# Graph attention over 128 graphs: h of the first two graphs made by VectorE, and the output's weights rounded ahead of the first scores

## The diff under test

GpSimd makes only the roots of graphs 0 and 1, counted on a semaphore of their own, and VectorE makes their h from mean and root. ScalarE rounds the output's weights in step -1 ahead of its h, and VectorE subtracts in step -1 ahead of the rest of h; both did so at the end of step 0.

```diff
--- before.py
+++ after.py
@@ -10,6 +10,8 @@
 AX_X = mybir.AxisListType.X
 
 HEADS = 12
+
+H_BY_DVE = 2
 
 PAIR = 2
 RING = 4
@@ -147,6 +149,7 @@
         s_blank = sem("s_blank")
         s_constants = sem("s_constants")
         s_small = sem("s_small")
+        s_first_root = sem("s_first_root")
         s_h = sem("s_h")
         s_x_bo = sem("s_x_bo")
         s_attn = sem("s_attn")
@@ -313,6 +316,15 @@
 
         @block.gpsimd
         def _(pool):
+            def first_root(graph):
+                place = graph % RING
+                pool.wait_ge(s_stats, graph + 1)
+                nc.gpsimd.tensor_tensor(var_eps[:, place, :], mean_var[:, place, 1:2], eps_column[:],
+                                        ALU.add).then_inc(s_first_root, 1)
+                pool.wait_ge(s_first_root, 2 * graph + 1)
+                nc.gpsimd.tensor_tensor(rstd[:, place, :], var_eps[:, place, :], minus_half[:],
+                                        ALU.pow).then_inc(s_first_root, 1)
+
             def scale_of_h(graph):
                 place = graph % RING
                 pool.wait_ge(s_stats, graph + 1)
@@ -323,12 +335,15 @@
 
             def root_of_h(graph):
                 place = graph % RING
-                pool.wait_ge(s_small, 3 * graph + 2)
+                pool.wait_ge(s_small, 3 * (graph - H_BY_DVE) + 2)
                 nc.gpsimd.tensor_tensor(rstd[:, place, :], var_eps[:, place, :], minus_half[:],
                                         ALU.pow).then_inc(s_small, 1)
 
             def make_h(graph):
-                pool.wait_ge(s_small, 3 * graph + 3)
+                pool.wait_ge(s_small, 3 * (graph - H_BY_DVE) + 3)
+                if graph == H_BY_DVE:
+
+                    pool.wait_ge(s_h, graph)
 
                 wait(pool, s_h_t, graph - 1)
                 nc.gpsimd.tensor_scalar(h_rows[:, graph % 2, :], x_in[:, graph % X_RING, :],
@@ -390,7 +405,9 @@
                                     fill=1.0, base=0, pattern=[[-1, 128]],
                                     channel_multiplier=1).then_inc(s_constants, 1)
             pool.wait_ge(s_constants, 4)
-            for graph in range(4):
+            for graph in range(H_BY_DVE):
+                first_root(graph)
+            for graph in range(H_BY_DVE, 4):
                 scale_of_h(graph)
                 root_of_h(graph)
                 make_h(graph)
@@ -780,6 +797,8 @@
                     round_o(s - 5)
                 if there(s + 1):
                     copy_v(s)
+                if s == -1:
+                    round_weight("o", 0)
                 if s % 2 and there(s - 4):
                     round_o(s - 4)
                 if there(s + 4):
@@ -817,8 +836,6 @@
             copy_qk(-2, 2)
             for s in range(-1, graphs - 2):
                 step(s)
-                if s == 0:
-                    round_weight("o", 0)
             finish()
 
 
@@ -979,6 +996,8 @@
                 if there(s + 7):
                     statistics(s + 7)
                     mean(s + 7)
+                if s == -1:
+                    rest_of_weight("o", 0)
                 if s % 2 and there(s - 5):
                     rest_of_o(s - 5)
                     rest_of_o(s - 4)
@@ -1001,12 +1020,20 @@
                 if there(s - 1):
                     turn_squares(s - 1)
 
+            def make_first_h(graph):
+                dve.wait_ge(s_first_root, 2 * graph + 2)
+                nc.vector.tensor_scalar(h_rows[:, graph % 2, :], x_in[:, graph % X_RING, :],
+                                        mean_var[:, graph % RING, 0:1], rstd[:, graph % RING, :],
+                                        ALU.subtract, ALU.mult).then_inc(s_h, 1)
+
             def first_statistics(graph):
                 statistics(graph)
                 mean(graph)
 
-            first_statistics(0)
-            first_statistics(1)
+            for graph in range(H_BY_DVE):
+                first_statistics(graph)
+            for graph in range(H_BY_DVE):
+                make_first_h(graph)
             rest_of_h(-4)
             rest_of_weight("q", 0)
             rest_of_h(-3)
@@ -1022,8 +1049,6 @@
             first_statistics(5)
             for s in range(-1, graphs - 2):
                 step(s)
-                if s == 0:
-                    rest_of_weight("o", 0)
             finish()
```

## What the kernel has to compute

```python
# x: (128, 128, 384), adj: (128, 128, 128), 12 heads of 32, float32
h = maximum(layernorm(x, eps=1e-5), 0.0)
q = (h @ Wq.T).reshape(B, N, 12, 32)
k = (h @ Wk.T).reshape(B, N, 12, 32)
v = (h @ Wv.T + bv).reshape(B, N, 12, 32)
a = einsum('bnhd,bmhd->bhnm', q, k) * 384 ** -0.5 + adj[:, None, :, :]
a = where(all(a == 0, axis=-1)[..., None], -inf, a)
a = nan_to_num(softmax(a, axis=-1))
o = einsum('bhnm,bmhd->bnhd', a, v).reshape(B, N, 384)
out = x + o @ Wo.T + bo
```

## Where the time went without the edit

| | before |
|---|---|
| median of 3 runs | 1111.08 us (1110.67 to 1111.21) |
| the profiled execution's own time | 1112.16 us |
| its span in the profile | 1110.4 us |
| TensorE (PE) busy | 1089.8 us (98%) |
| VectorE (DVE) busy | 1053.7 us (95%) |
| ScalarE (ACT) busy | 886.8 us (80%) |
| GpSimd (POOL) busy | 825.5 us (74%) |
| the chain that ended last, by engine | PE 93%, issue 2%, POOL 2%, ACT 2%, DVE 1% |

### Profiler output for the unedited kernel

How to read it: one execution, slowest core, us unless ns; L and a number is a source line. 1 busy time by engine, 2 the same in 40 slices (tenths; PEclk the granted TensorE clock), 3 DMA queues, 4 the chain that set the end, 5 groups by cost and what they waited for, 6 DMA issues and landing times.

```text
span 1110.4 us, 37846 instructions
## 1 busy us (share of the span) xinstructions
PE 1089.8 (98%) x12324; PEld 1023.8 (92%) x12324; DVE 1053.7 (95%) x4235; ACT 886.8 (80%) x3858; POOL 825.5 (74%) x1159
## 2 busy tenths in 40 slices
PE   6799999999999999999999999999999999999998
PEld 6689999999999999999999999999999999999996
DVE  5899999999999999999999999999999999999986
ACT  4878878888887887887788788888878878877875
POOL 5677777777787787787787777777877877877864
DMA  5378778777777787777777787787777877777764
GB/s 187 97 246 256 231 246 265 215 247 244 239 254 242 240 257 232 246 257 231 241 254 229 240 266 225 246 259 224 250 241 240 257 243 233 263 232 241 234 206 133
DMA packets 147379, 260.56 MB, mean 235 GB/s; under 512 B 16240, under 2 KB 131184, under 8 KB 147184
## 3 DMA queue, kind: packets, MB, share of 16 engines
q1 hardware_dynamic: 129328, 160.62, 47.5%
q10 hardware_dynamic: 17856, 97.53, 25.9%
HBM read 134.61 MB, written 123.47 MB: 232 GB/s over the span
## 4 chain that ended last, share of the span: by engine, by line
PE 93%; issue 2%; POOL 2%; ACT 2%; DVE 1%; DMA 0%; ACTq 0%; POOLq 0%
PE ps_turn L445 70%; PE ps_scores L496 10%; PE ps_turn L507 8%; PE ps_turn L458 5%; ACT probs L708 1%; POOL probs L350 1%; DVE scores L867 0%; POOL v_rows L367 0%; POOL h_rows L334 0%; DMA x_in<-in_x 0%; POOL rstd L327 0%; PE ps_turn L614 0%; PE ps_scores L458 0%; PE ps_scores L445 0%; ACT attn_t L736 0%
## 5 line engine op out<-in xcount | busy, mean ns | idle before, releaser
L708 ACT ACTIVATE probs<-scores,minus_max 128x128 f32<-128x128 f32 x1536 | 598.6, 395 | 97.8 <-DVE minus_max L867 97.8
L350 POOL TENSOR_TENSOR probs<-probs,factor 128x512 f32<-128x512 f32 x381 | 386.2, 1042 | 263.6 <-DVE factor L900 263.6
L867 DVE CUSTOM_DVE_ANT_0 scores<-ps_scores,adj_in 128x128 f32<-128x128 f32 x1536 | 343.8, 286 | 4.0 <-PE ps_scores L496 4.0
L708 ACT ACTIVATION_READ_ACCUMULATOR probs<-scores,minus_max 128x1 f32 x1536 | 297.2, 193 | 0.0
L876 DVE TENSOR_REDUCE max_abs<-scores 128x12 f32<-128x1536 f32 x128 | 223.3, 1744 | 0.2
L885 DVE STREAM_TRANSPOSE turned<-probs 128x1536 f32<-128x1536 f32 x125 | 221.2, 1770 | 0.4
L445 PE MATMUL ps_turn<-h_hi,w_k_hi 128*128 128x256 f32 x576 | 167.4, 291 | 4.0 <-ACT v_rows L691 3.2
L445 PE MATMUL ps_turn<-h_hi,w_q_hi 128*128 128x256 f32 x576 | 167.2, 290 | 1.4 <-DVE h_lo L854 1.2
L445 PE MATMUL ps_turn<-h_hi,w_q_lo 128*128 128x256 f32 x576 | 162.6, 282 | 0.0
L445 PE MATMUL ps_turn<-h_lo,w_q_hi 128*128 128x256 f32 x576 | 162.6, 282 | 0.0
L445 PE MATMUL ps_turn<-h_lo,w_k_hi 128*128 128x256 f32 x576 | 161.9, 281 | 0.0
(11 more groups left out here) (86 smaller groups left out, 2373.8 us busy)
## 6 DMA issues: line engine op xcount, KB each, us to landing
aside<-turned SPq DMA_DIRECT2D x500, 192.0 KB, 4.0
attn_t<-aside ACTq DMA_DIRECT2D x124, 768.0 KB, 6.0
x_in<-in_x SPq DMA_DIRECT2D x128, 192.0 KB, 4.7
out_rows_dram<-out_rows SPq DMA_DIRECT2D x128, 192.0 KB, 3.3
adj_in<-in_adj SPq DMA_DIRECT2D x128, 64.0 KB, 4.0
turned<-aside SPq DMA_DIRECT2D x1, 768.0 KB, 4.4
w_q<-in_L_gnn_Wq SPq DMA_DIRECT2D x1, 576.0 KB, 5.3
w_k<-in_L_gnn_Wk SPq DMA_DIRECT2D x1, 576.0 KB, 6.4
```

Of the source, the lines that this page charges most:

```text
L350: nc.gpsimd.tensor_tensor(probs[:, b, of, :], probs[:, b, of, :], factor[:, b, of].unsqueeze(2).to_broadcast([128, quads, nodes]), ALU.mul ...
L708: last = nc.scalar.activation(probs[:, b, h, :], scores[:, b, h // quads, h % quads, :], ACT.Exp, scale=-1.0, bias=minus_max[:, b, h // qu ...
L867: last = nc.vector.tensor_tensor_reduce(out=scores[:, graph % 2, t, j, :], in0=ps_scores[j][:, t * nodes:(t + 1) * nodes], in1=adj_in[:, p ...
```

## Forecast, written ahead of the run

The prediction took TensorE alone to bound the kernel from about 63 us, with waits for other engines before that. Its terms, 0.9 + 3.2 = 4.1 us less, gave 1107.0 us, range 1106.0 to 1108.6.

## Timing with the edit

Run time stayed within half a per cent, down by 0.36%.

The median went from 1111.21 us (7 runs) to 1107.42 us (7 runs, 1106.45 to 1108.13): 3.8 us less, ratio 0.9964 with the interval 0.9952 to 0.9976. The profiled execution took 1107.45 us.

The account below looks back on a forecast made before the run.

Parts of the forecast that it names:

- the earlier h: Before the first query product: VectorE makes the second h, there at about 6.4 us instead of 7.58; counted 0.9 of 1.2 us.
- The weights, counted as 3.2 us: End of step 0: without rounding and subtraction of the output's weights there, 3.2 of 4.0 us counted as gain.
- VectorE's pass over the second graph's scores: Second graph's scores: VectorE could start about 1.1 us after TensorE's product of 28.95, near 29.5 us instead of 33.50.
- the rounding of h that follows: After the second graph's scores: it waits for ScalarE's last exponential, so only 3.2 of the 4.0 us count.
- The room for the two passes: Step -1: passes of 1.16 and 1.36 us fit idle times of 1.74 us on ScalarE and 2.91 us on VectorE.
- TensorE alone sets the pace afterwards: From about 63 us: TensorE alone sets the pace, so time gained in the first 60 us reaches the end nearly whole.
- the sum of 4.1 us: Whole kernel: 0.9 us from h made earlier and 3.2 us from the output's weights, 4.1 us less.

## Looking back

### Why the prediction was right

It forecast 1107.0 us (1106.0 to 1108.6) from 1111.1; measured were 1107.42, from 1111.21. The main cause is the move of the output's weights: moved alone it took 3.6 us off (1111.67 to 1108.05 us on one chip). What the earlier h adds is small and differs: 0.2 us between that gain and the 3.8 us of both parts, each beside its own kernel before, and between runs with and without it 1.2 us (1108.05 against 1106.88) and 0.4 us (1108.12 against 1107.73, with idle turns of the identity ahead in both). These spreads overlap, so the times alone don't show it; the traces show it in some executions.

- The weights, counted as 3.2 us: from the first graph's scores to the fifth's it took 31.67 us before and 28.40 after, 3.27 us. The mechanism was as told. VectorE works in written order and stood 2.76 us until ScalarE, behind eleven exponentials, had done the rounding; and the rounding itself, 1.16 us, stood ahead of ScalarE's last exponential. With ScalarE's rounding alone moved the kernel took 1108.45 us, 3.2 us less than before; VectorE's pass of 1.36 us was worth only the 0.4 us more. The 0.4 us is within the spread of the times; the traces give 0.42. The timed 3.6 us are a little more than 3.27; the trace before has a wait of 0.90 us ahead of the second graph's attention that the others lack, and whether each execution before has it was not shown.
- VectorE's pass over the second graph's scores was forecast near 29.5 us, 4.0 us earlier, and started at 30.10, 3.40 us earlier. That step was off, and its sum was wrong: 1.1 us after TensorE's product of 28.95 us is 30.05, not 29.5. They come 1.08 us after the product, which started at 29.02, not earlier than before. Of the 4.0 us the prediction took off 0.8 for the rounding of h that follows; of the 3.40 us measured, 3.27 reached the fifth graph. So the term of 3.2 us came out by luck in part: a start put too early and too large a deduction offset each other.
- The room for the two passes: they fit, as told. After them ScalarE still waited 0.70 us for TensorE, and VectorE 2.51 us.
- The earlier h, counted as 0.9 us: the second h came at 6.42 us (forecast 6.4) and the first query product 0.83 us earlier. But the step from there to the first scores failed in the profiled execution: they came at 22.88 us, 0.08 later than before. Starting the products earlier does not by itself bring the first scores forward; they follow GpSimd's third h, which came at 12.86 us instead of 13.69, and from there on TensorE's pace. Its products kept the pace of 1.2 GHz until 14.9 us, against 13.3 us before, and that cost 0.91 us. In a second trace of the same kernel it was 11.5 us, the third h came at 12.52 and the first scores at 21.67 us, 1.1 us earlier than before. The prediction took the head start as a fixed sum and left the clock out; in these traces the first scores gained from nothing to 1.1 us by it, by when the clock rose. The Trainium skill, "TensorE: Matmul & The Clock Gate", section "What's actually happening", says that TensorE's clock starts out throttled, that activity releases it, and that the same kernel measures differently from run to run. The traces agree that it differs: 11.5 and 14.9 us for one kernel. That activity early on brings the rise forward they do not show: with turns of the identity ahead it came at 13.9 and 12.6 us.
- TensorE alone sets the pace afterwards: the shift is 3.78 us at step 6 and 3.78 us at the last step, as told. The spans of the two profiles differ by 0.9 us more, mostly one wait of 0.83 us at the end of the profiled execution before.

So the sum of 4.1 us against 3.8 rests on one term that came out right and one that differs from execution to execution. In the profiled pair the 3.78 us are 3.27 from the weights, -0.08 from the earlier h and 0.59 from the wait of 0.90 us, which the prediction didn't count: that the two sums agree so closely is partly luck. What sets the moment at which the clock rises stays open: 17 turns of the identity on TensorE ahead of its first products, 14 of them from 1.51 to 4.76 us, did not make it early (13.9 us with both parts, 12.6 with the weights alone).

### What to carry to other kernels

Look in the first steps of a pipeline for work that is needed only once and much later, but stands in an engine's written order between two things the next step waits for; here ScalarE's pass and VectorE's wait for it cost 2.86 us together and VectorE's own pass 0.42, and idle time ahead of the first scores took both passes for nothing. A microsecond gained ahead of TensorE's first long row of products should be counted as a range: see in several traces at what time the products change their pace, and which later input they wait for (here GpSimd's third h, which TensorE turned about 0.05 us after it was there in each trace). And before a difference of spans is read as a gain, compare the same step in both traces; here 0.9 of 4.7 us belonged to one execution's end.

### What the runs showed of the hardware

- The granted clock of the windows from 10 to 13 us reads 1.00 while products of 256 columns start every 0.21 us; only the starts of the products show the level of 1.2 GHz. TensorE had been at work without a gap from 8.88 us on when its pace changed at 14.9 us; in another execution of the same kernel the same took from 8.54 to 11.5 us.
- With the turns of the identity ahead and both parts, five of twelve executions had a mean granted clock of 0.997 or 0.998 and took 1110.0 to 1113.6 us, the others, at 1.000, 1106.8 to 1107.9. No trace of one of the five was taken, so where their clock fell is open, and so is whether that made them longer. With the first two h by VectorE and the weights left in place, the profiled execution had a mean of 0.998: after a wait of 1.92 us TensorE ran again from 31.22 us, its pace fell to 1.2 GHz at 32.6 us and rose at 36.0 us (granted clock 0.50 from 33 to 36 us). It cost nothing there: from the first graph's scores to the third's it took 16.51 us, and 16.53 in the kernel before, where the same wait of 1.92 us was followed by no fall.
- GpSimd and VectorE took longer beside each other: in the trace after, VectorE's subtraction for the output's weights took 1.68 us (1.36 in its old place), and GpSimd's addition on one column beside it, from 19.05 us, 1.30 us instead of 0.19. It lay in idle time and cost nothing. GpSimd's third h, which the first scores follow, took 1.66 us in every trace, beside VectorE's subtractions for the key weights (1.46 us from 11.02 us in the trace after); the first two h took 0.66 us on GpSimd in the trace before. The Trainium skill, "GPSIMD Engine Reference", section "1. Specifications", says that GpSimd shares its SBUF interfaces with VectorE and contends with instructions that have two SBUF inputs; these subtractions are such, and the trace agrees.
